# A three-layer audio transformer on one core: the list of dummy matmuls of two attention layers is emptied

**Trace summary.** How to read it: one execution, slowest core, us unless ns; L and a number is a source line. 1 busy time by engine, 2 the same in 40 slices (tenths; PEclk the granted TensorE clock), 3 DMA queues, 4 the chain that set the end, 5 groups by cost and what they waited for, 6 DMA issues and landing times.

```text
span 2472.6 us, 40865 instructions
## 1 busy us (share of the span) xinstructions
PE 2283.6 (92%) x13296; PEld 1911.6 (77%) x13297; DVE 996.2 (40%) x3037; ACT 654.7 (26%) x1436; POOL 392.4 (16%) x445
## 2 busy tenths in 40 slices
PE   5899999999999999999998399999958989988999
PEld 2588888888879888998997277777747777776667
DVE  2355554455533444444433333333324344343221
ACT  1233333333332333223222022222212122222221
POOL 0111000111001243224330300000033232220110
PEclk9999999999997877677766599999979687798997
DMA  7000000000010000000000111111140000000000
GB/s 190 0 1 1 1 0 0 0 0 0 1 77 1 1 13 13 13 0 13 13 13 4 57 35 35 35 35 35 35 170 22 13 13 13 13 13 6 21 18 9
DMA packets 41243, 57.80 MB, mean 23 GB/s; under 512 B 12563, under 2 KB 36800, under 8 KB 40032
## 3 DMA queue, kind: packets, MB, share of 16 engines
q1 hardware_dynamic: 28868, 44.34, 6.1%
q0 software_dynamic: 12288, 12.44, 2.0%
HBM read 39.58 MB, written 16.88 MB: 23 GB/s over the span
## 4 chain that ended last, share of the span: by engine, by line
PE 84%; issue 7%; DVE 3%; POOL 2%; DMA 2%; ACT 1%; SPq 0%; DVEq 0%; ACTq 0%; POOLq 0%
PE ps L745 74%; PE ps L870 5%; PE ps L717 2%; PE ps L895 1%; DMA region<-in_wo 1%; DVE mx L1296 1%; POOL routed_rows L1762 1%; DVE hid L1556 1%; PE ps L796 0%; ACT region L1102 0%; POOL rstd L1702 0%; DVE stats L1225 0%; PE ps L797 0%; DVE region L1298 0%; PE ps L692 0%
## 5 line engine op out<-in xcount | busy, mean ns | idle before, releaser
L745 PE MATMUL ps<-region 32*125 32x125 f32 (+11 forms) x6432 | 1140.4, 326 | 14.3 <-ACT region L1102 9.4
L745 PEld LDWEIGHTS ps<-region 125*125 125x125 f32 (+8 forms) x6432 | 929.1, 198 | 206.7 <-issue 90.5
L745 PE MATMUL ps<-xTa,region 96*128 96x125 f32 (+2 forms) x1248 | 296.3, 322 | 20.1 <-DVE xTb L1257 18.5
L1296 DVE TENSOR_REDUCE mx<-ps 125x3 f32<-125x375 f32 x320 | 175.1, 547 | 330.9 <-PE ps L745 315.6
L745 PE MATMUL ps<-xTb,region 96*128 96x125 f32 (+2 forms) x1248 | 289.7, 317 | 0.0
L1102 ACT COPY region<-ps 125x375 f32<-125x375 f32 x320 | 151.4, 473 | 422.5 <-PE ps L870 422.5
L745 PEld LDWEIGHTS ps<-xTa,region 96*128 96x128 f32 (+1 forms) x1248 | 194.0, 188 | 52.2 <-issue 28.5
L745 PEld LDWEIGHTS ps<-xTb,region 96*128 96x128 f32 (+1 forms) x1248 | 199.0, 189 | 22.7 <-issue 22.7
L870 PE MATMUL ps<-cst,region 125*125 125x125 f32 x960 | 187.0, 309 | 18.7 <-ACT region L1075 18.7
L444 POOL TENSOR_TENSOR nudge<-cst 1x1 f32<-1x1 f32 x112 | 20.6, 184 | 1046.3 <-DMA expert_rows<-region 407.4
L1075 ACT ACTIVATE region<-region 125x375 f32<-125x375 f32 x320 | 167.1, 522 | 54.2 <-DVE region L1298 54.2
(11 more groups left out here) (170 smaller groups left out, 2255.8 us busy)
## 6 DMA issues: line engine op xcount, KB each, us to landing
region<-routed_rows SPq DMA_DIRECT2D x74, 96.0 KB, 1.9
expert_rows<-region SPq DMA_DIRECT2D x70, 96.0 KB, 1.6
region<-in_m SPq DMA_DIRECT2D x1, 4608.0 KB, 13.8
region<-in_a SPq DMA_DIRECT2D x1, 3840.0 KB, 11.9
region<-in_a SPq DMA_DIRECT2D x1, 2880.0 KB, 21.8
out<-region SPq DMA_DIRECT2D x8, 357.0 KB
region<-in_m1a SPq DMA_DIRECT2D x1, 2304.0 KB, 22.6
region<-in_m1b SPq DMA_DIRECT2D x1, 2304.0 KB, 32.4
```

Source lines behind the costliest of these rows:

```text
L745: return nc.tensor.matmul(o, lhsT, rhs, start=first, stop=last)
L1296: ch.after(V.tensor_reduce(m, scores_view(s), AX.X, ALU.max))
```

**Old kernel.**

| what | value |
|---|---|
| median of 3 runs | 2490.18 us (2488.47 to 2501.74) |
| the profiled execution's own time | 2474.46 us |
| its span | 2472.6 us |
| mean granted TensorE clock | 0.873 |
| TensorE matmul busy | 2283.6 us (92%), 13296 instructions |
| VectorE, ScalarE, GpSimd busy | 40%, 26%, 16% |
| chain that ended last: share on TensorE | 84%, and 7% issue |
| granted clock, 790 to 1330 us (layer 1) | 0.72 |
| granted clock, 1840 to 2180 us (most of layer 2) | 0.82 |
| matmul instructions of 128x128 by 128x137 (the dummies) | x512, 122.2 us busy, mean 363 ns |
| TensorE's waits from 790 to 1330 us, the three listed | 5.4, 4.2 and 1.8 us |
| TensorE's waits from 1840 to 2180 us, the three listed | 14.5, 13.3 and 6.2 us |

**Reference program.**

```python
h = tok(x)                                   # 32 clips x 125 tokens x 192
h = h + attn0(layernorm(h))                  # 12 heads of 64
h = h + attention1(layernorm(h))             # 12 heads of 16
h = h + moe(layernorm(h))                    # 8 experts, the best 2 of each token
h = h + attn2(layernorm(h))                  # 6 heads of 32, with anchors
h = h + last_ffn(layernorm(h))
# each attention, per clip and head (125 x 125 scores):
attn = softmax(q @ k.T * scale)              # float32 throughout
out  = (attn @ v) ... @ Wo
```

**Patch.** The list of each layer becomes empty, so `probs_transposed` issues no dummy matmul in any layer. The wait for the exponential and the three transposes stay where they are. A separate set of six dummies at the start of layers 1 and 2 (`keep_warm`) stays.

```diff
-WARM = [[], [1, 1, 2, 3], [0, 0, 1, 1]]
+WARM = [[], [], []]
```

**After the run.** New time over old: 1.0549, so slower.

| | before | after |
|---|---|---|
| median | 2495.27 us (2488.47 to 2501.74, 4 runs) | 2635.61 us (2625.59 to 2670.7, 4 runs) |
| ratio to before | | 1.0549, 95% interval 1.0489 to 1.061 |
| the profiled execution's own time and span | 2474.46 and 2472.6 us | 2670.7 and 2668.9 us |
| mean granted TensorE clock | 0.873 | 0.767 |
| TensorE matmul busy, instructions | 2283.6 us, 13296 | 2490.1 us, 12784 |

The kernel issues 512 fewer matmul instructions and is 140 us slower.

What follows compares the result with a forecast made beforehand. TensorE was taken to bound both attention layers, with its granted clock deciding the speed. Slower clocks were to add 45 us in layer 1 and 15 us in layer 2, plus 60 in sum, giving 2550 us, range 2425 to 2650 us.

Steps and rivals of the forecast that it cites:

- layer 2's clock was to go from 0.85 to 0.76 and cost 15 us: Layer 2: without dummies filling idle time the granted clock falls to 0.76 from 0.85, 420 us for 405, plus 15.
- The instruction counts of my sums: Layers 1 and 2: 3097 instructions less 256 at 4.73 a microsecond; 2332 that count at 5.56 a microsecond.
- Layer 1 from 0.72 to about 0.60, plus 45 us: Layer 1, at the edge between two clock levels: the clock falls without dummies, 600 us for 555, plus 45.
- The dummies were to act by their density: Layer 1: dummies, 137 columns on 128 rows, are denser than the 32-row scores and 17-column products; removal lowers the clock.
- The removed work was to save 64 us at an unchanged clock: Layers 1 and 2: taking 128 dummies from each saves about 46 us in layer 1 and 18 us in layer 2.
- 18 us of it in layer 2: Layer 2: unit 0's pair only lengthens the exponential wait; unit 1's pair gives 0.57 us a clip, 18 us in all.
- The strongest way to the other side: Both layers: clock independent of these dummies, time falls 64 us to 2426 us; chance of faster by over 0.5%: 0.27.

**Why the prediction was wrong.**

The change took 512 dummy matmul instructions out of attention layers 1 and 2. I forecast 2550 us in a range of 2425 to 2650 us from a before of 2490 us. Measured were 2635.61 us, 5.5% above before: the direction was right, and the loss of 140 us was more than twice the 60 us forecast.

**The main cause is the lost clock of layer 2.** With the dummies out of layer 2 alone the kernel took 105 us more (2601.56 for 2496.68 us), and layer 2 went from a granted clock of 0.82 and 449 us to 0.52 and 575 us in the profiles. With them out of layer 1 alone it took 37 us more. The sum of 142 us is the measured 140 us. The trace has the levels 1.00 and 0.50, 2.4 and 1.2 GHz, and in the kernel before a clip of layer 2 took 10.74 us at the first (1966.29 to 1977.03 us) and 17.90 us at the second (1922.52 to 1940.42 us). The Trainium skill, in TensorE: Matmul & The Clock Gate, section "The HAM clock gate", says that the default state is the throttled one and that activity releases it. The trace agrees at the start of layer 2: in the kernel without dummies TensorE waited 24.66 us for the first normalized rows, up to 1900.99 us, the clock was at 0.50 from 1882 to 1902 us, and it had 0.90 from 1906 to 1910 us, behind some 5 us of projections.

**The step that failed: layer 2's clock was to go from 0.85 to 0.76 and cost 15 us.** It went to 0.52 and cost 105 us. I had treated the clock as a level that sinks a little with each dummy that goes. It has two levels, and what matters is whether it comes back. At the start of the second clip of layer 2 the wait for the exponential grew from 0.78 to 1.54 us, the clock fell there, and it stayed at 0.50 to the end of the layer (1960 to 2448 us in one window). The kernel before also lost it, behind a wait of 2.57 us for turned rows, and had it back after some 7 us, with its dense dummies among the thin products. The row that told this was in the trace of before: one stretch of 36 us (1922 to 1958 us) at 0.50 with TensorE busy nearly all the while. I read it as a price for the low clock and not as a warning that layer 2 can stay there. The instruction counts of my sums were rates times lengths and not counts: for layer 2 I had 2332 left on the path, where the trace has 2304 with all the dummies in it (1840 to 2245 us). The miss does not come from there but from the clock.

**Layer 1 from 0.72 to about 0.60, plus 45 us: right, in part by luck.** The runs showed 0.62 and plus 37 us with its dummies out alone, and 0.58 and plus 67 us in the profiled execution of the changed kernel. But I had taken the layer to start at 790 us, and it starts near 715 us: the layer has 3499 instructions in 627 us, and the same reckoning (3499 less 256, at 4.73 a microsecond) gives 686 us, plus 59, an estimate from these windows. The clock a little above my 0.60 and the stage cut short made up for each other.

**The dummies were to act by their density, 137 columns on all 128 rows: right, and stronger than I thought.** With the same dummies contracting over 32 rows, at the same places and with the same columns, the kernel took 2901.76 us, plus 405 us; with 17 columns on 128 rows 2846.6 us, plus 350 us. In both the clock was 0.50 to 0.52 through both layers, and over the whole kernel TensorE was 94 to 95% busy. That the clock goes by the share of dense work in the whole mix is my reading of these runs; no run varied the density in steps.

**The removed work was to save 64 us at an unchanged clock, 18 us of it in layer 2.** The clock did not hold, so this could not be seen as such. In layer 2 the saving vanished at the low clock: a clip took 17.90 us with its four dummies (1922.52 to 1940.42 us, before) and 17.79 us without (1931.11 to 1948.90 us, after), because waits of 1.28 us for the exponential and 0.77 us for turned rows opened in their place. That is one pair of clips and not an average.

**The strongest way to the other side, that the clock does not depend on these dummies and the time falls to 2426 us, did not happen.** Its argument, that without waits TensorE is as busy as before, is the one that the two kernels with sparse dummies refute: as busy in layer 1 as ever (744.58 of 750 us with 17 columns), at the low level. The Trainium skill's same section says that the gate goes by how busy TensorE has been. Here the profile's busy time and the granted clock part: 40.00 of 40 us busy at 0.50 in the kernel with 32-row dummies. The measurement decides, and the profile's busy share must not be taken for the activity that counts.

**What of the two places in layer 2?** With only the pair in front of the long wait kept, the kernel took 66 us more than before; with only the other pair, 80 us more; with neither, 105 us. So filling the wait is not the whole of it, and half the dummies do not hold the clock: with the wait at 0.78 us, as before, the clock fell behind it all the same, and for the last 156 us of the layer it was at 0.50. The kernel before lost its clock behind such a wait too, though seldom (2119.49 us). How much of each pair's worth is holding the clock and how much is getting it back was not separated, nor was the time at a fixed clock, which no run could set.

**What to carry to other kernels.**

Read the granted clock beside TensorE's busy share, stage by stage: a stage that is 99% busy at 0.50, as layer 1 was with dummies of 17 columns, has lost much of its speed without any line of waits that shows it. A dense filler matmul in a stretch of thin products (few rows, few columns) can be worth more than its time: here the fillers took 122 us of busy time, and the kernel was still 140 us faster with them. A thin filler did the opposite. To find where a stage begins, use an instruction that only that stage has, and not a change in the clock. Where the trace shows even one long stretch at the low level with the engine busy, price the case that the whole stage stays there, not only the mean between two levels.

**What was not expected of the hardware.**

The same 13296 matmul instructions, with 512 of them contracting over 32 rows instead of 128, ran at a mean clock of 0.728, where the seven runs of the kernel before beside them had 0.855 to 0.867, and took 405 us more. Both sparse variants were slower than having no dummies at all (2901.76 and 2846.6 us against 2635.61 us). And a low clock did not mend itself by continuous work: with dummies of 17 columns TensorE was busy for 744.58 of 750 us of layer 1 at 0.50, and in layer 2 without dummies 93% of 488 us at 0.50. Nor do the dense dummies make the high clock certain: the kernel before, with all of them, still stood at 0.50 from 1922 to 1958 us.
